# One-hots of a sampling attention made from places spread by DMA, by ScalarE and VectorE, with the first attention's query masks moved to VectorE

**Profiler page.** One profiled execution on the slowest core, in us unless ns is written; L12 is line 12 of the kernel. 1 busy time (PEld: TensorE's weight loads), 2 busy tenths in 40 slices (PEclk: granted clock), 3 DMA queues, 4 the chain that ended last, 5 costly groups with the idle time before them and its releaser, 6 DMA issues.

```text
span 2987.6 us, 72639 instructions
## 1 busy us (share of the span) xinstructions
PE 2069.5 (69%) x23976; PEld 1683.5 (56%) x23977; DVE 1558.0 (52%) x4406; ACT 1226.6 (41%) x3069; POOL 1083.0 (36%) x1201
## 2 busy tenths in 40 slices
PE   3999878888896389289999984884233255777760
PEld 2666667778786257167777763562122134766650
DVE  3565557777777533555555555334665651222225
ACT  2333247777776124156666641222122112444430
POOL 1111220100010726412222224231577772777771
PEclk9899879999998599689999995895555577989985
DMA  2000000000002113200000013202111333333326
GB/s 82 1 0 0 23 11 14 16 13 14 16 13 100 54 44 82 69 1 1 0 0 0 0 38 117 52 19 109 33 50 47 89 87 81 105 96 95 99 57 253
DMA packets 123058, 147.89 MB, mean 49 GB/s; under 512 B 27199, under 2 KB 103547, under 8 KB 121147
## 3 DMA queue, kind: packets, MB, share of 16 engines
q1 hardware_dynamic: 97779, 98.63, 11.4%
q0 software_dynamic: 25088, 46.59, 4.7%
HBM read 90.24 MB, written 59.36 MB: 50 GB/s over the span
## 4 chain that ended last, share of the span: by engine, by line
PE 38%; issue 18%; DVE 16%; POOL 13%; ACT 8%; DMA 3%; SPq 2%; DVEq 1%; POOLq 0%; ACTq 0%
POOL m_sorted_x L2002 7%; POOL m_y L2025 4%; PE psum L819 4%; PE psum L837 3%; ACT scratch L1452 3%; PE psum L2149 2%; PE psum L1341 2%; PE psum L2155 2%; PE psum L2175 2%; PE psum L1350 2%; PE psum L1366 2%; ACT scratch L926 2%; PE psum L1394 2%; DVE scratch L2494 1%; PE psum L427 1%
## 5 line engine op out<-in xcount | busy, mean ns | idle before, releaser
L2002 POOL DMA_INDIRECT m_sorted_x<-scratch x352 | 343.3, 975 | 127.7 <-issue 101.3
L926 ACT ACTIVATE scratch<-psum 128x1024 bf16<-128x1024 f32 x320 | 322.4, 1049 | 25.5 <-PE psum L819 24.6
L2471 DVE COPY scratch<-psum 88x512 f32<-88x512 f32 (+2 forms) x156 | 107.3, 688 | 420.2 <-PE psum L2162 417.5
L2025 POOL DMA_INDIRECT m_y<-xnT,scratch x224 | 220.6, 985 | 223.8 <-ACT xnT L2267 157.9
L819 PE MATMUL psum<-scratch 128*128 128x128 bf16 x2560 | 212.8, 230 | 65.3 <-ACT scratch L926 48.5
L2155 PE MATMUL psum<-scratch,xnT 128*128 x784 | 189.2, 387 | 91.1 <-issue 56.2
L1237 POOL TENSOR_TENSOR scratch<-scratch 128x1024 f32<-128x1024 f32 x64 | 121.5, 1898 | 350.5 <-DVE scratch L1285 350.5
L837 PE MATMUL psum<-scratch 128*128 128x32 bf16 x7680 | 245.7, 178 | 0.1
L1452 ACT ACTIVATE scratch<-psum,scratch 128x128 f32<-128x128 f32 x512 | 180.0, 377 | 136.1 <-DVE scratch L1278 136.1
L2025 POOL DMA_INDIRECT m_y<-scratch x200 | 196.9, 985 | 97.2 <-issue 48.8
L837 PEld LDWEIGHTS psum<-scratch 128*128 128x128 bf16 x7680 | 231.4, 97 | 0.2 <-ACT scratch L926 0.2
(11 more groups left out here) (343 smaller groups left out, 4958.6 us busy)
## 6 DMA issues: line engine op xcount, KB each, us to landing
scratch<-m_sorted_x SPq DMA_DIRECT2D x432, 65.0 KB, 1.9
scratch<-m_y SPq DMA_DIRECT2D x16, 1024.0 KB, 5.8
scratch<-in_m_up SPq DMA_DIRECT2D x1, 5808.0 KB
m_sorted_x<-scratch POOLq DMA_INDIRECT x352, 2.3
m_sorted_x<-in_m_pad SPq DMA_DIRECT2D x83, 65.0 KB, 2.5
scratch<-scratch SPq DMA_DIRECT2D x32, 168.0 KB, 2.5
scratch<-in_ctx SPq DMA_DIRECT2D x2, 2048.0 KB, 11.2
scratch<-m_y SPq DMA_DIRECT2D x16, 256.0 KB, 2.8
```

The costliest lines, as they stand in the source:

```text
L926: nc.scalar.activation(oh[n % 4], places_at[n % 2], ACT.Relu).then_inc(rla.sem, 1)
L2002: nc.gpsimd.indirect_dma_start(out=sorted_x, out_offset=bass.IndirectOffsetOnAxis(ap=index[i][:, n:n + 1], axis=0), in_=staged[i][:, n * R ...
L2025: nc.gpsimd.indirect_dma_start(out=y_rows, out_offset=bass.IndirectOffsetOnAxis(ap=y_index[q][:, i:i + 1], axis=0), in_=ys[q % RING][:, i ...
L2471: nc.vector.tensor_copy(hTs[u % 2][0:rows], bank[6 + u % 2][0:rows, :]).then_inc(hc.sem, 1)
```

**Starting point.**

| what | value |
|---|---|
| median of three runs | 2984.55 us (2978.21 to 2984.76) |
| the profiled execution: its time, its span | 2989.45 us, 2987.6 us |
| busy in the span: PE, DVE, ACT, POOL | 69%, 52%, 41%, 36% |
| first attention's steps | about 74 to 340 us of the span |
| second attention's steps | about 417 to 945 us of the span |
| 450 to 900 us: busy PE, DVE, ACT, POOL | 380.31, 337.90, 326.04, 42.74 us of 450 |
| 450 to 900 us: granted clock, DMA share | 0.91, 0.06 |

**Reference program.**

```python
scores = jnp.einsum('bqhd,bkhd->bhqk', qh, kh) / jnp.sqrt(jnp.asarray(D_HEAD, qh.dtype))
attn = jax.nn.softmax(scores, axis=-1)
out = jnp.einsum('bhqk,bkhd->bqhd', attn, vh).reshape(B, S, D_MODEL)
return out @ w_out.T + b_out
```

```python
loc_x = jnp.mod(ref + off + loc, sign_lens[:, None, None, None])
xg = loc_x / (key_len - 1) * 2.0 - 1.0
ix = ((xg + 1.0) * key_len - 1.0) / 2.0
x0 = jnp.floor(ix)
dx = ix - x0
i0 = x0.astype(jnp.int32)
i1 = i0 + 1
w0 = (1.0 - dx)[..., None]
w1 = dx[..., None]
sk = 0.5 * (w0 * _gather_pad0(Kh, i0) + w1 * _gather_pad0(Kh, i1))
sv = 0.5 * (w0 * _gather_pad0(Vh, i0) + w1 * _gather_pad0(Vh, i1))
scores = jnp.einsum('bhqd,bhqkd->bhqk', Qh / math.sqrt(HD), sk)
attn = jax.nn.softmax(scores, axis=-1)
ctx = jnp.einsum('bhqk,bhqkd->bhqd', attn, sv)
return jnp.einsum('bqd,ed->bqe', ctx, Wo) + bo
```

**Patch.** In the second attention the places of a sequence (80 rows of 128 queries, bf16) are turned once, copied to SBUF, stored to DRAM, and read back by five DMAs, each of which spreads 16 rows (4 KB) to all 128 partitions (`spread_places`). Three of the five pieces become one-hots on VectorE by one comparison with the partition's number. The other two do so on ScalarE, by a Square and a Relu, each in two halves. The matmuls of `places` and the selector constants are gone. The pieces of two sequences have buffers, and the sampled rows have four PSUM banks instead of two. The sum of the weighed values is ten accumulating matmuls with the identity instead of a reduction on VectorE; the product of softmax and cell weights moves to GpSimd, and one bf16 part of keys and values moves from GpSimd to ScalarE. In the first attention VectorE masks the queries straight from PSUM, ScalarE's copy of them is gone, and the steps of TensorE and VectorE are put in another order.

```diff
-            p.wait_ge(qkv.sem, qkv.at(g, 3 * b + 1))
-            p.wait_ge(st.sem, st.at(g, (b - GB + 1) * QUADS))
-            nc.gpsimd.tensor_tensor(
-                qm[b % GB].rearrange("p (r q) -> p r q", r=4),
-                qT[:, b % GB * P:(b % GB + 1) * P].unsqueeze(1).to_broadcast([P, 4, P]),
-                row_mask.unsqueeze(2).to_broadcast([P, 4, P]), ALU.mult).then_inc(qm_p.sem, 1)
...
+        def mask_queries(g, b):
+            v.wait_ge(qkv.sem, qkv.at(g, 2 * b + 2))
+            v.wait_ge(st.sem, st.at(g, (b - GB + 1) * QUADS))
+            nc.vector.scalar_tensor_tensor(
+                qm[b % GB].rearrange("p (r q) -> p r q", r=4), bank[7][:, P:2 * P].unsqueeze(1).to_broadcast([P, 4, P]),
+                bqk[:, 0:1], row_mask.unsqueeze(2).to_broadcast([P, 4, P]), ALU.add, ALU.mult).then_inc(qm_p.sem, 1)
...
         def step(g, b, c):
             if more(g, b + 1):
                 row_max(g, b + 1)
+            if more(g, b + 1):
+                split_max(g, b + 1, c)
+            if more(g, b + 2):
+                mask_queries(g, b + 2)
             if b:
                 normalise(g, b - 1, c)
-            if more(g, b + 1):
-                split_max(g, b + 1, c)
-            if b:
                 update(g, b - 1)
                 stats(g, b - 1)
...
         def step(g, b):
-            t.wait_ge(nmc.sem, nmc.at(g, b + 1))
-            turned_scores(g, b, 0)
+            if more(g, b):
+                t.wait_ge(nmc.sem, nmc.at(g, b + 1))
+                turned_scores(g, b, 0)
+            if b >= 2:
+                project_out(g, b - 2)
             if more(g, b + 1):
                 natural(g, b + 1)
-            if b:
-                weigh(g, b - 1)
             if more(g, b + 2):
                 project(g, b + 2)
-            turned_scores(g, b, 1)
+            if more(g, b):
+                turned_scores(g, b, 1)
+            if b and more(g, b - 1):
+                weigh(g, b - 1)
             if more(g, b + 1):
                 turn_max(g, b + 1)
-            if b:
-                project_out(g, b - 1)
...
-            nc.scalar.activation(qT[:, slot], bank[7][:, P:2 * P], ACT.Identity, bias=bqk[:, 0:1]).then_inc(qkv.sem, 1)
...
+    PIECE = H * P
+    OWN = 3
...
-    sampled = [bank[4], bank[5]]
+    cxT = arena.take(P)
+    places = nc.dram_tensor("a1_places", (GB, R, P), BF16, kind="Internal").ap()
+    sampled = [bank[0], bank[1], bank[4], bank[5]]
+    q_bank, rows_bank = bank[3], bank[2].bitcast(BF16)
...
+        def sample_weights(g, b):
+            p.wait_ge(pwd.sem, pwd.at(g, b + 1))
+            at = b % GB * 2 * R
+            nc.gpsimd.tensor_tensor(aw.rearrange("p (k i h) -> p k i h", i=2, h=H),
+                                    w01[:, at:at + 2 * R].rearrange("p (k i h) -> p k i h", i=2, h=H),
+                                    pw.rearrange("p (k h) -> p k h", h=H).unsqueeze(2).to_broadcast([P, NK, 2, H]),
+                                    ALU.mult).then_inc(awd.sem, 1)
         def step(g, b):
             if more(g, b + 2):
                 turn_in(g, b + 2)
             if more(g, b + 1):
                 split_kv(g, b + 1)
+            if b and more(g, b - 1):
+                sample_weights(g, b - 1)
...
+        def spread_places(g, b):
+            s.wait_ge(rtc.sem, rtc.at(g, b + 1))
+            s.dma_start(places[b % GB], rT[b % 2][0:R]).then_inc(stored.sem, 16)
+            s.wait_ge(stored.sem, stored.at(g, 16 * (b + 1)))
+            for k in range(NK):
+                s.wait_ge(gat.sem, gat.at(g, (b - 2) * OCTS + 2 * (k + 1)))
+                s.dma_start(hots[b % 2][:, k * PIECE:(k + 1) * PIECE],
+                            places[b % GB, k * H:(k + 1) * H, :].rearrange("r q -> (r q)").unsqueeze(0)
+                            .to_broadcast([P, PIECE])).then_inc(landed[b % 2][k].sem, 16)
+        def step(g, b):
+            if more(g, b + 1):
+                shift_kv(g, b + 1)
+            if more(g, b + 2):
+                spread_places(g, b + 2)
...
         def turn_rows(g, b):
             t.wait_ge(idx.sem, idx.at(g, b // GB + 1))
-            for i in range(2):
-                at = (b % GB * 2 + i) * P
-                ins = nc.tensor.transpose(bank[7].bitcast(BF16)[:, (4 + i) * P:(5 + i) * P], rows[:, at:at + P],
-                                          core.ident_b)
-            ins.then_inc(rtt.sem, 1)
-        def places(g, n):
-            b, m = divmod(n, OCTS)
-            if m == 0:
-                t.wait_ge(rtc.sem, rtc.at(g, b + 1))
-            wait_onehot(t, g, n - 2)
-            for j in range(8):
-                r = m * 8 + j
-                ins = nc.tensor.matmul(places_at[n % 2][:, j * P:(j + 1) * P], sel[:, r % HR * P:(r % HR + 1) * P],
-                                       rT[:, (b % 2 * 2 + r // HR) * P:(b % 2 * 2 + r // HR + 1) * P],
-                                       start=True, stop=True)
-            ins.then_inc(bc.sem, 1)
...
             if m % 2 == 0:
-                t.wait_ge(gc.sem, gc.at(g, c - 1))
-            wait_onehot(t, g, n)
+                t.wait_ge(gc.sem, gc.at(g, c - 3))
+                k = m // 2
+                if k < OWN:
+                    t.wait_ge(hot.sem, hot.at(g, b * OWN + k + 1))
+                else:
+                    t.wait_ge(hota.sem, hota.at(g, b * (NK - OWN) + k - OWN + 1))
...
-                                           oh[n % 4][:, j * P:(j + 1) * P],
+                    ins = nc.tensor.matmul(sampled[c % 4][:, h * 4 * DH:(h + 1) * 4 * DH],
+                                           hots[b % 2][:, at:at + P],
...
-        def turn_ctx(g, b):
-            t.wait_ge(cxd.sem, cxd.at(g, b + 1))
-            nc.tensor.transpose(bank[7][:, 0:P], cx, core.ident).then_inc(cxt.sem, 1)
+        def sum_ctx(g, b):
+            t.wait_ge(vpd.sem, vpd.at(g, b + 1))
+            t.wait_ge(cxc.sem, cxc.at(g, b))
+            t.wait_ge(xd.sem, xd.at(g, b))
+            for r in range(2 * NK):
+                ins = nc.tensor.matmul(bank[7][:, 0:P], pv[:, r * P:(r + 1) * P], core.ident,
+                                       start=r == 0, stop=r == 2 * NK - 1)
+            ins.then_inc(cxt.sem, 1)
...
-            nc.scalar.activation(rT[:, b % 2 * 2 * P:(b % 2 + 1) * 2 * P], bank[7].bitcast(BF16)[:, 4 * P:6 * P],
-                                 ACT.Copy).then_inc(rtc.sem, 1)
+            a.wait_ge(stored.sem, stored.at(g, 16 * (b - 1)))
+            nc.scalar.activation(rT[b % 2][0:R], rows_bank[0:R, b % 2 * P:(b % 2 + 1) * P], ACT.Copy) \
+                .then_inc(rtc.sem, 1)
...
-        def onehot(g, n):
-            a.wait_ge(bc.sem, bc.at(g, n + 1))
-            a.wait_ge(gat.sem, gat.at(g, n - 3))
-            nc.scalar.activation(oh[n % 4], places_at[n % 2], ACT.Relu).then_inc(rla.sem, 1)
+        def middle_part(g, b):
+            a.wait_ge(kvd.sem, kvd.at(g, b + 1))
+            nc.scalar.activation(parts(b)[:, 1, 0], kvr, ACT.Copy).then_inc(kvl.sem, 1)
+        def halves(b, k, half):
+            at = k * PIECE + half * (PIECE // 2)
+            return hots[b % 2][:, at:at + PIECE // 2]
+        def squares(g, b, k, half):
+            if half == 0:
+                a.wait_ge(landed[b % 2][k].sem, landed[b % 2][k].at(g, 16 * (b // 2 + 1)))
+            nc.scalar.activation(halves(b, k, half), halves(b, k, half), ACT.Square, bias=token, scale=-1.0) \
+                .then_inc(sq.sem, 1)
+        def hits(g, b, k, half):
+            a.wait_ge(sq.sem, sq.at(g, 2 * (b * (NK - OWN) + k - OWN) + half + 1))
+            ins = nc.scalar.activation(halves(b, k, half), halves(b, k, half), ACT.Relu, bias=ones[:, 0:1], scale=-1.0)
+            if half == 1:
+                ins.then_inc(hota.sem, 1)
...
         def step(g, b):
+            if b and more(g, b - 1):
+                copy_values(g, b - 1, NK - 1)
+            if b >= 2:
+                copy_ctx(g, b - 2)
+            if b and more(g, b - 1):
+                exps(g, b - 1)
             if not more(g, b):
-                if more(g, b - 1):
-                    copy_values(g, b - 1, NK - 1)
-                    exps(g, b - 1)
-                copy_ctx(g, b - 2)
                 return
-            for m in range(OCTS):
-                if m not in DVE_OCTS:
-                    onehot(g, b * OCTS + m)
-                if m == 1 and b:
-                    copy_values(g, b - 1, NK - 1)
-                if m == 3 and b >= 2:
-                    copy_ctx(g, b - 2)
-                if m == 3 and b:
-                    exps(g, b - 1)
-                if m in (3, 5, 7, 9):
-                    copy_values(g, b, (m - 3) // 2)
-                if m == 4 and more(g, b + 1):
-                    high_part(g, b + 1)
-                if m == 6 and b % GB == 1 and more(g, b + 3):
-                    copy_q(g, b + 3)
-                if m == 6 and b % 2 == 0 and more(g, b + 2):
-                    copy_qn(g, b + 2)
-                if m == 7 and more(g, b + 1):
```

(146 more changed lines are left out.)

112 lines of the change are left out of this document (46 added, 66 removed).

**Predicted.** It took a loop between ScalarE and the DMA to set the second attention's step, 15.6 us; 2984.6 - 41 (steps) + 14 (lead-in) - 9 (first attention) = 2948 us, 2895 to 3010 in 8 of 10 cases.

**Effect.** New time over old: 1.0057, so slower.

The changed kernel takes 3001.29 us (median of five runs, 2998.79 to 3007.16), beside 2984.55 us of the kernel before: the ratio is 1.0057, with a 95% interval of 1.003 to 1.0084. It is slower, by about 17 us. The profiled execution has a span of 2999.5 us, 11.9 us more than that of before. It is an execution at the median, while the profiled one of the kernel before took 2989.45 us, 4.9 us over its median; that is the rest of the 17 us.

A forecast was written before the change was run, and what follows sets the result against it.

The forecast's parts named there:

- The loop of the landing: Second attention: ScalarE 5.1 us, store about 2.2 us, four pieces landing, say 7 us; 14.3 us a sequence.
- The mis-sized term: Second attention: four spread pieces, 2 MB, land in say 7 us, from 2 MB transfers of 6.3 and 8.4 us.
- what then sets the step is a loop between ScalarE and the DMA: Second attention: this loop sets the step, 14.3 us, with waits and TensorE's clock 15.6 us a sequence.
- the forecast gain of 41 us: Second attention: 1.3 us saved a sequence, times 32 sequences, 41 us.
- The old step: Second attention before the change: 267 one-hot activations in 450 us, 26.7 sequences of ten, 16.9 us a sequence.
- The lead-in: Second attention: the first sequence waits for store, spread and ScalarE's passes before sampling runs freely, about 14 us more, once.
- The first attention: First attention: new order hides TensorE's idling before the maxima's turn, less a ScalarE wait and VectorE mask; 9 us saved.
- The way to a slower end: Second attention: spreading one 4 KB row group lands at half rate, loop 18 us, kernel about 3020 us; slower 0.18.
- the 12 us that the forecast allowed it: Second attention: with ten small matmuls added and `places` removed, TensorE should not pass 12 us a sequence.

**Why the prediction was wrong.**

The main cause of the measured outcome: the change takes work off the second attention's engines, but ties them in two loops through ScalarE's queue, which works in order, and in the steps that these loops set each takes as long as the old step or longer. The steps go in groups of four, two short and two long. The short ones took 15.8 and 15.5 us on average where they had taken 15.1 and 14.5, and in a traced one each loop took 15.2 us. The long ones took 18.6 and 18.1 us (before 20.7 and 17.2). The pace of the whole stage is therefore 16.25 us a sequence where it was 16.11, and no faster step makes up for the longer lead-in, 13.4 us. What shows the loops is that shortening one brings little and shortening both brings much. Against a changed kernel at 1.0057 of the time before, spreading half of the bytes gave 1.0004, the middle part of keys and values (a copy by ScalarE) ahead of the squares 1.0054, both together 0.9815, with short steps of 12.0 and 13.3 us. And with all pieces of one-hots made by VectorE the kernel was at 0.9964, with the middle part early as well at 0.9719, 2907.58 us. What sets the long steps stays open: both cuts together left them at 17.6 and 18.0 us.

**The loop of the landing: right in kind, too short, and not in every step.** The forecast named the loop from the copied rows of places through their store, their spread by DMA and ScalarE's two kinds of pass (squares and hits) to the next copied rows, and gave it 14.3 us: 5.1 on ScalarE, 2.2 for the store, 7 for four landed pieces. The traced step has 4.7 us on ScalarE, 2.1 us from the store's issue to the spread's (and 0.3 to 0.9 us ahead of it, as the issuing queue also serves the shift), and 8.15 us from the spread's first issue to the squares. The mis-sized term is the landing: it was taken from transfers of 2 MB that landed in 6.3 and 8.4 us in one piece. In the long steps, half of all, ScalarE waited less than 0.1 us for a landing, so this loop did not set them. One pass of ScalarE took 1.14 us where the forecast used about 1. The Trainium skill, in "ScalarE: Activation LUTs", section "What ACT_TABLE_LOAD costs", gives an activation with a pointer as bias 280 ns and 0.833 ns a column; that is an estimate of 1133 ns for 1024 columns, and the trace agrees with its 1142 and 1139 ns.

**The step that failed: "what then sets the step is a loop between ScalarE and the DMA", one loop, 15.6 us with all waits.** There were two, and they set only half of the steps. The middle part of keys and values had been GpSimd's; the change gives it to ScalarE and puts it behind the squares, and those wait for the spread. With that the shift of keys and values, without which TensorE can't start a sequence, comes late in three of four steps: TensorE waited 55.4 us for it from 450 to 900 us. The forecast counted this copy as one more short pass and not as a link in TensorE's way. Two loops of about equal length, coupled through the same queue, and the long steps beside them made 16.25 us a sequence, and the forecast gain of 41 us became a loss of 4 us from the first sequence to the last.

**The old step was taken too long for the whole stage.** Counting one-hots from 450 to 900 us gave 16.9 us a sequence; over the whole stage it is 16.11, since the last eight steps ran faster than that stretch in both kernels, 13.5 and 13.6 us on average. Over 20 steps in the middle it was 16.9 us before and 17.0 after, where 15.6 had been forecast. Even a new step of 15.6 us would have saved 16 us, not 41.

**The lead-in was right:** about 14 us forecast for the first store, spread and passes, 13.4 us in the traces, where ScalarE waits 8.6 us for the first landing and then makes passes for 8.3 us. **The first attention was right in the trace only:** 9 us forecast; its last update came 8.5 us earlier in the changed kernel. With the first attention's half of the change alone the kernel took 0.9996 of the time before (0.9982 to 1.0011), so the runs do not confirm a gain at the end of the kernel.

**The way to a slower end was named in part.** The forecast's slow case was a spread at half the rate and a loop of 18 us. The traced landing was slower than assumed by a sixth, and no more; the slow end came from the second loop and a lead-in that no faster step paid for. The range ended at 3010 us and holds 3001.29 by its width, not by that mechanism; the direction and the likeliest time of 2948 us were wrong.

**TensorE's clock went along, and its share is not separated.** From 450 to 900 us it was granted 0.91 of full speed before and 0.80 after: it changes between two levels, 2.4 and 1.2 GHz. In the traced step TensorE idled 2.93 us, began again at 603.40 us, and from 604 to 606 us was granted 0.50, the lower level. It was busy about 12.9 us a sequence (342 us of 450, at 17.0 us a step), over the 12 us that the forecast allowed it, but less than any of the four mean steps. The clock alone does not hold the pace: with half of the bytes spread the short steps fell to 14.5 and 14.4 us at 0.79, and the kernel at 0.9719 had 0.85. What the lower level adds to TensorE's part of the second loop no run here took out.

**What to carry to other kernels.**

When work moves to an engine that works its queue in order, write down every loop that then passes through that queue from one step to the next, with all its links, and compare each with the old step: here the step did not fall though every engine was less busy. Look first whether all steps are of one kind; a loop read in one step may not set the next. A wait that disappears in one place and comes up in another while the time stays points to two loops side by side; shorten both before judging either. A small copy on which another engine's start hangs belongs ahead of anything that waits for a transfer.

**What the runs showed of the hardware that had not been expected.**

One piece of 2048 columns costs ScalarE four passes, 4.4 us (2.19 and 2.18 us in the timeline), and VectorE one comparison of 746 ns from bf16 to bf16. The Trainium skill, in "ScalarE: Activation LUTs", section "Rules for kernel authors", names relu, additions and products as work for VectorE, which is up to about three times as fast in bf16; for this comparison the trace has a ratio of 5.9, as ScalarE goes over the data twice. For one pass over the data the ratio is 2.9 (2.18 us to 746 ns), which agrees.

In the first attention VectorE's small cast (64 columns) had taken 892 ns in the median, and takes 195 ns in the changed kernel, in which GpSimd no longer masks the queries; below are the kernel before, then the kernel after (shortest/median/longest ns).

```profile
L359 DVE CAST scratch<-scratch x32: 183/892/1056, 59.9 to 324.4; 128x64 bf16<-128x64 f32 x32
```

```profile
L358 DVE CAST scratch<-scratch x32: 195/195/198, 60.5 to 315.1; 128x64 bf16<-128x64 f32 x32
```

In the timeline of before the cast (183.49 us) starts while GpSimd's mask runs (183.21 us), and both end within 0.04 us of each other:

```profile
183.21 1.05 POOL L332 TENSOR_TENSOR scratch<-scratch 128x512 f32<-128x512 f32 x1 [6.74 <-ACT scratch L518]
...
183.49 0.81 DVE L359 CAST scratch<-scratch 128x64 bf16<-128x64 f32 x1
```

The Trainium skill states in "GPSIMD Engine Reference", section "1. Specifications", that GpSimd's SBUF interfaces are shared with VectorE and contended by VectorE's two-port modes; the common end of the two fits it, but no run here shows which mode the cast runs in, and none took the mask away by itself.
